# Values' products moved to the end of their slot, and the output's transpose moved between scores and subtraction, in four attentions

## The chip, the cores and the metric

The kernel runs on one core of a Trainium2 chip. The metric is the device time in microseconds. Three runs of the kernel before took 2060.56, 2056.49 and 2060.95 us, so the median is 2060.56 us. A further execution was recorded by the hardware profiler; it took 2061.37 us with a span of 2059.6 us, and every duration in this document comes from such a recorded execution.

## The reference, cut to what matters

The input is 32 sequences of 128 positions and 128 channels. Eight stages follow each other, each adding its result to x. Four of them hold an attention of 16 heads over 128 positions; the other four are an expert-choice network, a recurrence, a hashed mixture and a zone network. The change touches the attentions alone:

```python
# first (L0) and, with a mask, third attention (L2): 16 heads of 8 channels
scores = jnp.einsum('bhsd,bhtd->bhst', q, k) / jnp.sqrt(jnp.float32(d))
attn = jax.nn.softmax(scores, axis=-1)
out = jnp.einsum('bhst,bhtd->bhsd', attn, v)      # then reshaped, @ Wo + bo
# second (L1_ffn): 16 heads of 4 channels; its output goes to a router and a mixture
# fourth (L3): 32 softmaxes, two for each of 16 heads
diff_weights = a1 - lam * a2
attn_output = jnp.einsum('bhts,bhsd->bhtd', diff_weights, v)
```

## The kernel before, in words

`attention` (L131) is called four times, as a0, a1, a2 and a3. Each call walks over the 32 batches in steps; every engine has its own written list of calls for one step (`step_16` for the three calls with 16 score matrices, `step_32` for a3 with 32), and each engine executes its list strictly in the order written. The engines meet through semaphores. In one step different stages work on different batches: b+3 is normalised, b+2 is projected to queries, keys and values, b+1 has its keys spread out, b goes through its softmax, b-1 gets its values' products and b-2 its output projection.

The work on the engines, by the helper names of the code:

- `slot(b, u, p)` on TensorE calls `scores` (L645 to L685). It does two things in one mixed run of small matmuls of 32 rows each. It computes the scores of the following group of eight heads, position by position, for the maximum (L676). It also computes those of the present group again in the turned layout (L684). It waits for the maximum of the present group, and for the exponential of the group that used the same buffer before.
- `less_maximum` (L690) subtracts the maxima by matmuls of full size, and lets ScalarE's `exp` (L516) start.
- `maximum` (L354) on VectorE reduces the following group's scores, and starts as soon as the slot's matmuls are done.
- `values` (L704) multiplies the exponentials by the values: 16 matmuls written in fp32, each into 32 of the 128 output partitions; the trace has 32 instructions for them. ScalarE copies the result out of PSUM in `u_keep` (L522), and TensorE turns it in `turn_back` (L713).
- `o_turn` (L718) turns the divided output of a batch, `o_keep` (L526) copies that out, and `project` (L723 or L726) multiplies it by the output weights. In a1 `m_keep` (L531) and `route` (L731) follow.
- `stack` (L642 and L643) spreads the queries or keys over the 32-row groups with eight matmuls of full size. For the queries it waits for `qlo`, the low half that VectorE writes in `q_low` (L334, or L332 in a2). ScalarE copies the result in `k_keep` (L506) or `q_keep` (L511).

In `step_16` the TensorE list of one step is: slot 0, `x_turn`, `less_maximum` 0, (`route`), `turn_back`, `stack` of the keys, `dense`, slot 1, `less_maximum` 1, `o_turn`, `values`, `stack` of the queries, `project`. On VectorE the maximum of the group that slot 1 scored stands ahead of `k_low`, `q_low` and `v_bias` of batch b+2:

```python
                    if there(b, 1):
                        following(b, u, 1)
                    ...
                    elif there(b, 2):
                        lows(b + 2, u)
```

In `step_32` there are four slots a step. `values` stands twice: after slot 1's `turn_back`, ahead of a `stack` of keys, and after slot 3's `o_turn`, ahead of a `stack` of queries.

In steps 8 and later ScalarE also converts a piece of a later stage's weights at the end of a step (`high_of_weights`, L119): 16 pieces in a0, 8 in a1, 6 in a2.

Of the kernel before, what the change touches and what calls it, by code (L numbers as in the profile page):

```python
# [77 lines left out]
def wait(eng, sem, value):  # L78

    if isinstance(value, int) and value < 1:  # L80
        return
    eng.wait_ge(sem, value)
# [48 lines left out]
def attention(nc, m, name, nsub, hd, vd, scale, own, masked, differs, ends, sel, known, ahead=(), ahead_in=None,  # L131
# [7 lines left out]
    with ExitStack() as ctx:  # L139
# [62 lines left out]
        def there(b, d):  # L202

            return 0 <= b + d < B
# [3 lines left out]
        with nc.Block() as block:  # L208
# [270 lines left out]
            @block.scalar  # L479
            def _(act):  # L480
                act.preload_act_table(ACT.Exp)

                def x_keep(b, u):
                    act.wait_ge(xT_done, b + 1)
                    wait(act, q_done, b - 1)
                    wait(act, kv_done, b - 1)
                    act.activation(xnT[:, u, :], in_ps[:, 0, :], ACT.Copy).then_inc(xnT_ready, 1)

                def q_high(b, u):
                    wait(act, qstack, NH * (b - 1))  # L490
                    if masked:
                        act.wait_ge(qm_ready, b + 1)
                        act.activation(hi[:, u, 0, :], qm[:, u, :], ACT.Copy).then_inc(qhi, 1)
                        return
                    act.wait_ge(kv_done, b + 1)
                    act.activation(hi[:, u, 0, :], in_ps[:, 1, :], ACT.Identity, bias=m["col"][f"{name}_q"]).then_inc(qhi, 1)

                def k_high(b, u):
                    act.wait_ge(kv_done, b + 1)
                    wait(act, kstack, NH * (b - 1))  # L500
                    act.activation(hi[:, u, 1, :], in_ps[:, 2, :], ACT.Identity, bias=m["col"][f"{name}_k"]).then_inc(khi, 1)

                def k_keep(b, u, half):
                    act.wait_ge(kstack, NH * b + half + 1)
                    wait(act, st_done, NP * (b - 2) + 2 * (half + 1))
                    act.activation(kst[:, u, 4 * half:4 * half + 4, :], stack_ps[:], ACT.Copy).then_inc(kst_ready, 1)  # L506

                def q_keep(b, half):
                    act.wait_ge(qstack, NH * b + half + 1)
                    wait(act, st_done, NP * (b - 2) + 2 * (half + 1))  # L510
                    act.activation(qst[:, b % 2, 4 * half:4 * half + 4, :], stack_ps[:], ACT.Copy).then_inc(qst_ready, 1)  # L511

                def exp(b, u, p):
                    act.wait_ge(st_done, NP * b + p + 1)
                    wait(act, pv_done, NH * b + p // 2 - 1)
                    act.activation(pr[:, u if NH == 1 else p // 2, pair(p)], s_ps[:, pair(p)], ACT.Exp, scale=scale).then_inc(p_ready, 1)  # L516

                def u_keep(b, half):
                    n = NH * b + half
                    act.wait_ge(pv_done, n + 1)  # L520
                    wait(act, ut_done, n)
                    act.activation(u_sb[:], o_ps[:], ACT.Copy).then_inc(u_ready, 1)  # L522

                def o_keep(b, u):
                    act.wait_ge(oT_done, b + 1)
                    act.activation(oT[0:VW, u, :], out_ps[0:VW, 0, :], ACT.Copy).then_inc(oT_ready, 1)  # L526

                def m_keep(b, u):
                    act.wait_ge(y_done, b + 1)
                    act.wait_ge(mT_free, b + 1)  # L530
                    act.activation(mT[:, u, :], out_ps[:, 1, :], ACT.Identity, bias=m["col"]["a1_o"]).then_inc(mT_ready, 1)  # L531

                def highs(b, u):
                    if masked:
                        k_high(b, u)
                        q_high(b, u)
                    else:
                        q_high(b, u)
                        k_high(b, u)

                def step_16(b, u):
                    v = 1 - u
                    if own and there(b, -3):
                        m_keep(b - 3, v)
                    if there(b, 2):
                        x_keep(b + 2, u)
                    if there(b, 0):
                        exp(b, u, 0)
                    if there(b, 1):
                        k_keep(b + 1, v, 0)  # L550
                    if masked and there(b, 2):
                        k_high(b + 2, u)
                        q_high(b + 2, u)
                    elif there(b, 2):
                        highs(b + 2, u)
                    if there(b, 0):
                        exp(b, u, 1)
                    if there(b, -2):
                        o_keep(b - 2, u)
                    if there(b, -1):  # L560
                        u_keep(b - 1, 0)
                    if there(b, 2):
                        q_keep(b + 2, 0)
                    high_of_weights(act, m, split, b)

                def step_32(b, u):
                    v = 1 - u
                    if there(b, -1):
                        u_keep(b - 1, 0)
                    if there(b, 0):  # L570
                        exp(b, u, 0)
                    if there(b, 2):
                        highs(b + 2, u)
                    if there(b, 1):
                        k_keep(b + 1, v, 0)
                    if there(b, 0):
                        exp(b, u, 1)
                    if there(b, -1):
                        u_keep(b - 1, 1)
                    if there(b, 1):  # L580
                        k_keep(b + 1, v, 1)
                    if there(b, 0):
                        exp(b, u, 2)
                    if there(b, 2):
                        q_keep(b + 2, 0)
                    if there(b, 3):
                        x_keep(b + 3, v)
                    if there(b, 0):
                        exp(b, u, 3)
                    if there(b, -1):  # L590
                        o_keep(b - 1, v)
                    if there(b, 2):
                        q_keep(b + 2, 1)
                    high_of_weights(act, m, split, b)

                if NH == 1:
                    over_steps(act, step_16, -2, B + 3)
                else:
                    over_steps(act, step_32, -3, B + 1)

            @block.tensor
            def _(pe):
# [136 lines left out]
                def step_16(b, u):  # L739
                    v = 1 - u  # L740
                    if there(b, 0):
                        slot(b, u, 0)
                    if there(b, 2):
                        x_turn(b + 2, u)
                    if there(b, 0):
                        less_maximum(b, 0)
                    if own and there(b, -3):
                        route(b - 3, v)
                    if there(b, -2):
                        turn_back(b - 2, 0)  # L750
                    if there(b, 1):
                        stack(b + 1, v, True, 0)
                    if there(b, 2):
                        dense(b + 2, u)
                    slot(b, u, 1)
                    if there(b, 0):
                        less_maximum(b, 1)
                    if there(b, -2):
                        o_turn(b - 2, u)
                    if there(b, -1):  # L760
                        values(b - 1, v, 0)
                    if there(b, 2):
                        stack(b + 2, u, False, 0)
                    if there(b, -2):
                        project(b - 2, u)

                def step_32(b, u):
                    v = 1 - u
# [11 lines left out]
                        less_maximum(b, 1)  # L780
                    if there(b, -1):
                        turn_back(b - 1, 0)
                        values(b - 1, v, 1)
                    if there(b, 1):
                        stack(b + 1, v, True, 1)
                    if there(b, 0):
                        slot(b, u, 2)
                        less_maximum(b, 2)
# [8 lines left out]
                        less_maximum(b, 3)  # L797
                    if there(b, -1):
                        o_turn(b - 1, v)
                    if there(b, 0):  # L800
                        values(b, u, 0)
                    if there(b, 2):
                        stack(b + 2, u, False, 1)

                if NH == 1:
                    over_steps(pe, step_16, -2, B + 3)
# [1727 lines left out]
```

## Time and profile before

| what | before |
|---|---|
| median of three runs | 2060.56 us |
| profiled execution, its time | 2061.37 us |
| profiled execution, its span | 2059.6 us |
| TensorE busy (matmul) | 1693.8 us, 82% |
| VectorE busy | 1306.2 us, 63% |
| ScalarE busy | 1259.9 us, 61% |
| GpSimd busy | 506.5 us, 25% |
| `values` matmuls (L704), main group | 138.4 us in 4096 instructions |

Busy time says how long an engine had work in flight. A busy share of 82% does not say that TensorE sets the pace at each moment: matmuls overlap, and their ends are modelled. What sets the pace within a step is read from the timeline, from the start of one instruction to the start of the next, and from the idle time in brackets with the engine whose work ended it. The trace names a releaser in each such bracket; "issue" means that it shows none.

### The profile page before, as it was taken

Reading aid. Unit: us, or ns where it says so; the run is one execution under the profiler, and the core shown is the slowest. Engines: PE = TensorE matmul, PEld = TensorE weight load, DVE = VectorE, ACT = ScalarE, POOL = GpSimd, SP = SyncE. Lnnn points to the kernel's source line nnn. Section 1 sums busy time; section 2 is a strip of 40 time slices with the busy share of each in tenths; the row PEclk is TensorE's granted clock in tenths of the full one; section 3 lists DMA queues with packets and bytes.
Section 4 is the critical chain, followed back from the end, with each engine's and each line's share of the span. In section 5 each row is a group of like instructions: output and inputs, shape, how many; then the busy total and the mean of one; then the engine's idle time right before and its main releaser. Section 6 shows DMA issues by size and latency. Waiting matters only on the chain. (4 is left out here: it accounts for less than half of the span.)

```text
span 2059.6 us, 67844 instructions
## 1 busy us (share of the span) xinstructions
PE 1693.8 (82%) x27632; PEld 1298.0 (63%) x27632; DVE 1306.2 (63%) x3420; ACT 1259.9 (61%) x2248; POOL 506.5 (25%) x734
## 2 busy tenths in 40 slices
PE   3999657775577799969996888868879888897898
PEld 2888546662234688747774666644467777776787
DVE  3788467767423576544455777766757777776565
ACT  2898334442223688738983565546657777773788
POOL 1122134444202222228882111121120000003000
PEclk9999768896898899979998999998889999997899
DMA  7000000000000100000000000000020000000000
GB/s 292 9 3 3 1 1 2 1 2 0 2 3 2 63 3 3 3 1 2 2 2 1 2 2 2 2 2 1 1 84 3 3 3 3 3 3 1 12 18 18
DMA packets 10003, 29.11 MB, mean 14 GB/s; under 512 B 2122, under 2 KB 6619, under 8 KB 8548
## 3 DMA queue, kind: packets, MB, share of 16 engines
q1 hardware_dynamic: 9268, 21.95, 2.9%
q8 instruction: 226, 3.70, 0.8%
q10 hardware_dynamic: 432, 2.83, 0.3%
q14 instruction: 77, 0.63, 0.1%
HBM read 22.68 MB, written 2.10 MB: 12 GB/s over the span
## 5 line engine op out<-in xcount | busy, mean ns | idle before, releaser
L354 DVE TENSOR_REDUCE a_mx<-a_s 128x8 f16<-128x1024 f32 x320 | 391.0, 1222 | 201.6 <-PE a_s L676 201.1
L516 ACT ACTIVATE big<-a_s 128x1024 f32<-128x1024 f32 x256 | 262.4, 1025 | 90.7 <-PE a_s L690 90.0
L236 POOL COPY a_vx<-a_v 128x128 f32<-128x128 f32 (+1 forms) x128 | 35.7, 279 | 688.4 <-issue 651.1
L690 PE MATMUL a_s<-negident,a_mx 128*128 128x128 f16 x2560 | 199.1, 221 | 0.0
L690 PEld LDWEIGHTS a_s<-negident,a_mx 128*128 128x128 f16 x2560 | 160.1, 100 | 22.6 <-issue 0.6
L1288 POOL TENSOR_TENSOR m_h_lo<-m_h,m_h_hi 128x512 f16<-128x512 f32 x128 | 145.7, 1161 | 56.1 <-ACT m_h_hi L1276 34.6
L676 PE MATMUL a_s<-a_kst,a_qst 32*128 32x128 f16 x2560 | 128.7, 218 | 28.7 <-ACT big L516 24.8
L704 PE MATMUL a_o<-big,a_vx 128*32 128x128 f32 x4096 | 138.4, 276 | 0.0
L676 PEld LDWEIGHTS a_s<-a_kst,a_qst 32*128 32x128 f16 x2560 | 74.7, 93 | 90.8 <-issue 62.9
L1313 DVE SCALAR_TENSOR_TENSOR x_all<-m_z_ps,m_wgt_s,x_all 128x128 f32<-128x128 f32 x256 | 72.1, 344 | 90.8 <-PE m_z_ps L1244 90.4
L684 PE MATMUL a_s<-a_qst,a_kst 32*128 32x128 f16 x2560 | 128.0, 218 | 0.7 <-DVE a_mx L354 0.6
L511 ACT ACTIVATE a_qst<-a_stack 128x512 f16<-128x512 f32 x160 | 95.4, 596 | 41.5 <-PE a_stack L643 41.5
L522 ACT ACTIVATE a_u<-a_o 128x512 f32<-128x512 f32 x160 | 95.4, 596 | 36.0 <-PE a_o L704 36.0
L704 PEld LDWEIGHTS a_o<-big,a_vx 128*32 128x32 f32 x4096 | 104.0, 109 | 16.9 <-issue 5.4
L713 PE MATMUL a_out<-mats,a_u 128*128 128x128 f32 x640 | 98.9, 277 | 14.9 <-issue 12.0
L2235 DVE SCALAR_TENSOR_TENSOR z_h_lo<-z_h,z_w_all,z_h_hi 128x512 f16<-128x512 f32 x96 | 72.1, 751 | 55.6 <-ACT z_h_hi L2214 53.7
L1271 ACT ACTIVATE m_h<-m_h_ps,cols 128x512 f32<-128x512 f32 x128 | 85.2, 688 | 34.0 <-PE m_h_ps L1232 34.0
L506 ACT ACTIVATE a_kst<-a_stack 128x512 f16<-128x512 f32 x160 | 96.1, 600 | 8.7 <-PE a_stack L643 6.9
L1516 POOL TENSOR_TENSOR big<-e_h,big 128x512 f16<-128x512 f32 x64 | 74.4, 1163 | 82.2 <-ACT big L1642 80.1
L1639 ACT ACTIVATE e_h<-e_h_ps 128x512 f32<-128x512 f32 x64 | 38.2, 597 | 85.1 <-PE e_h_ps L1685 82.5
L1242 PE MATMUL m_z_ps<-pool,m_h_hi 128*128 128x128 f16 x512 | 89.0, 219 | 1.5 <-POOL m_h_lo L1288 1.1
L1244 PE MATMUL m_z_ps<-pool,m_h_lo 128*128 128x128 f16 x512 | 89.0, 219 | 0.0
(353 smaller groups left out, 5449.1 us busy)
## 6 DMA issues: line engine op xcount, KB each, us to landing
pool<-in_e_w SPq DMA_DIRECT2D x2, 2048.0 KB, 10.3
ctxT<-in_ctxT ACTq DMA_DIRECT2D x1, 2048.0 KB, 9.3
x_all<-in_x SPq DMA_DIRECT2D x4, 512.0 KB, 12.7
pool<-in_m_w SPq DMA_DIRECT2D x2, 1024.0 KB, 6.0
pool<-in_z_wa SPq DMA_DIRECT2D x1, 2048.0 KB, 8.0
pool<-in_z_wb SPq DMA_DIRECT2D x1, 2048.0 KB, 12.5
out<-z_o SPq DMA_DIRECT2D x32, 64.0 KB, 1.5
mats<-in_mats SPq DMA_DIRECT2D x1, 1472.0 KB
```

Of the source, the lines that this page charges most:

```text
L354: dve.tensor_reduce(mx[:, p % 2, :], s_ps[:, pair(p)].rearrange("p i j t -> p (i j) t"), AX.X, ALU.max).then_inc(mx_ready, 1)
L506: act.activation(kst[:, u, 4 * half:4 * half + 4, :], stack_ps[:], ACT.Copy).then_inc(kst_ready, 1)
L511: act.activation(qst[:, b % 2, 4 * half:4 * half + 4, :], stack_ps[:], ACT.Copy).then_inc(qst_ready, 1)
L516: act.activation(pr[:, u if NH == 1 else p // 2, pair(p)], s_ps[:, pair(p)], ACT.Exp, scale=scale).then_inc(p_ready, 1)
L522: act.activation(u_sb[:], o_ps[:], ACT.Copy).then_inc(u_ready, 1)
L676: last = pe.matmul(s_ps[:, i, j, :], qst[r, u, c, :], kst[r, u, c, :], start=first, stop=True, skip_group_check=True)
L684: pe.matmul(s_ps[:, i, j, :], kst[r, u, c, :], qst[r, u, c, :], start=first, stop=False, skip_group_check=True)
L690: last = pe.matmul(s_ps[:, i, j, :], mx[:, p % 2, 4 * n + j:4 * n + j + 1].broadcast_to([P, P]), m["negident"][:], start=False, stop=True, ...
L704: last = pe.matmul(o_ps[W * i:W * i + W, jj, :], vx[:, u, h // 2 if differs else h, :], pr[:, u if NH == 1 else half, i, jj, :], start=Tru ...
L713: last = pe.transpose(out_ps[:, jj, :], u_sb[:, jj, :], m["mat"]["ident"])
L1242: pe.matmul(z_ps[:, e % 2, i, :], h_hi[:, e % 4, f, t], w2_hi[:, e, f, :], start=(f == 0), stop=False)
L1288: nc.gpsimd.tensor_tensor(h_lo[:, e % 4, f, :], h[:, e % 2, f, :], h_hi[:, e % 4, f, :], ALU.subtract).then_inc(hlo_ready, 1)
```

## The change

In the lists of one step the calls are reordered; no instruction is added or removed, and no wait is added. In `step_16` on TensorE, `o_turn` moves from behind `less_maximum` 1 to ahead of it, and `values` moves from ahead of the queries' `stack` to behind `project`, the last place of the step, with slot 0 of the next step after it. On ScalarE, `o_keep` moves ahead of `exp` 1, and `u_keep` moves behind `q_keep` and `high_of_weights`. In `step_32` both `values` change places with the `stack` that followed them, and on ScalarE `k_keep` of the second half moves ahead of `u_keep`.

```diff
@@ step_16, ScalarE
+                    if there(b, -2):
+                        o_keep(b - 2, u)
                     if there(b, 0):
                         exp(b, u, 1)
-                    if there(b, -2):
-                        o_keep(b - 2, u)
-                    if there(b, -1):
-                        u_keep(b - 1, 0)
                     if there(b, 2):
                         q_keep(b + 2, 0)
                     high_of_weights(act, m, split, b)
+                    if there(b, -1):
+                        u_keep(b - 1, 0)
@@ step_32, ScalarE
+                    if there(b, 1):
+                        k_keep(b + 1, v, 1)
                     if there(b, -1):
                         u_keep(b - 1, 1)
-                    if there(b, 1):
-                        k_keep(b + 1, v, 1)
@@ step_16, TensorE
                     slot(b, u, 1)
+                    if there(b, -2):
+                        o_turn(b - 2, u)
                     if there(b, 0):
                         less_maximum(b, 1)
-                    if there(b, -2):
-                        o_turn(b - 2, u)
-                    if there(b, -1):
-                        values(b - 1, v, 0)
                     if there(b, 2):
                         stack(b + 2, u, False, 0)
                     if there(b, -2):
                         project(b - 2, u)
+                    if there(b, -1):
+                        values(b - 1, v, 0)
@@ step_32, TensorE
                     if there(b, -1):
                         turn_back(b - 1, 0)
-                        values(b - 1, v, 1)
                     if there(b, 1):
                         stack(b + 1, v, True, 1)
+                    if there(b, -1):
+                        values(b - 1, v, 1)
...
                     if there(b, -1):
                         o_turn(b - 1, v)
+                    if there(b, 2):
+                        stack(b + 2, u, False, 1)
                     if there(b, 0):
                         values(b, u, 0)
-                    if there(b, 2):
-                        stack(b + 2, u, False, 1)
```

## Rows read from the trace of the kernel before

**Rows 1.** Windows: stretch, its length, busy us per engine (instructions), granted clock, DMA, GB/s.
```profile
35.00:225.00 190.00, 182.94 (x3511) 153.37 (x3509) 148.28 (x338) 156.20 (x301) 42.51 (x98) 1.00 0.10 40
670.00:890.00 220.00, 195.88 (x3584) 163.02 (x3584) 139.76 (x327) 166.71 (x330) 52.81 (x135) 0.95 0.05 17
1160.00:1420.00 260.00, 220.84 (x3307) 149.69 (x3305) 181.42 (x517) 145.48 (x255) 35.57 (x82) 0.97 0.01 2
1580.00:1880.00 300.00, 262.10 (x5500) 214.09 (x5500) 226.63 (x554) 218.85 (x375) 28.50 (x75) 0.99 0.01 3
```

**Rows 2.** Waits in a0, 60 to 210 us: who for whom, total us, times, longest.
```profile
PEld a_stack L642 <- DVE a_lo L334: 5.4, 27, 0.2
PEld a_s L676 <- ACT a_kst L506: 4.8, 27, 0.2
```

**Rows 3.** Timeline of a0: start, duration, engine, line, operation, count, idle before and releaser.
```profile
101.29 0.09 PEld L676 LDWEIGHTS a_s<-a_kst,a_qst 32*128 32x128 f16 x2 [0.18 <-ACT a_kst L506]
...
101.73 1.23 DVE L354 TENSOR_REDUCE a_mx<-a_s 128x8 f16<-128x1024 f32 x1 [0.63 <-PE a_s L676]
...
102.29 1.02 ACT L516 ACTIVATE big<-a_s 128x1024 f32<-128x1024 f32 x1
102.29 0.81 PEld L704 LDWEIGHTS a_o<-big,a_vx 128*32 128x32 f32 x32
102.30 1.08 PE L704 MATMUL a_o<-big,a_vx 128*32 128x128 f32 x32
102.88 0.34 DVE L334 SCALAR_TENSOR_TENSOR a_lo<-a_in,cols,a_hi 128x128 f16<-128x128 f32 x1
...
103.30 0.10 PEld L642 LDWEIGHTS a_stack<-a_hi,sel_q 128*128 128x128 f16 x1 [0.20 <-DVE a_lo L334]
...
103.44 0.60 ACT L522 ACTIVATE a_u<-a_o 128x512 f32<-128x512 f32 x1
...
103.77 0.44 PE L726 MATMUL a_out<-mats,a_oT 128*128 128x128 f32 x2
...
104.13 0.09 PEld L676 LDWEIGHTS a_s<-a_kst,a_qst 32*128 32x128 f16 x2
...
104.98 0.27 ACT L487 ACTIVATE a_xnT<-a_in 128x128 f32<-128x128 f32 x1
...
106.85 0.09 PEld L676 LDWEIGHTS a_s<-a_kst,a_qst 32*128 32x128 f16 x2 [0.18 <-ACT a_kst L506]
```

**Rows 4.** Timeline of a1, from a slot 0 to `route`.
```profile
786.11 0.09 PEld L676 LDWEIGHTS a_s<-a_kst,a_qst 32*128 32x128 f16 x2
...
786.29 0.36 ACT L531 ACTIVATE a_mT<-a_out,cols 128x128 f32<-128x128 f32 x1
...
787.00 0.30 PEld L731 LDWEIGHTS a_o<-router_w,a_mT 128*128 128x128 f32 x2
```

**Rows 5.** Timeline of a2, the queries' stack and the next slot 0.
```profile
1257.09 0.10 PEld L642 LDWEIGHTS a_stack<-a_hi,sel_q 128*128 128x128 f16 x1 [0.56 <-DVE a_lo L332]
...
1257.83 0.59 PE L661 MATMUL a_s<-a_nbq,identb 128*128 128x512 bf16 x2
```

**Rows 6.** Timeline of a3, from one turn_back to the next.
```profile
1700.05 0.63 PE L713 MATMUL a_out<-mats,a_u 128*128 128x128 f32 x4 [0.35 <-issue]
...
1700.60 1.08 PE L704 MATMUL a_o<-big,a_vx 128*32 128x128 f32 x32
...
1701.62 0.23 PE L642 MATMUL a_stack<-a_hi,sel4x_k 128*128 128x128 f16 x1
...
1702.17 0.23 PE L676 MATMUL a_s<-a_kst,a_qst 32*128 32x128 f16 x2
...
1702.96 0.61 PE L713 MATMUL a_out<-mats,a_u 128*128 128x128 f32 x4
...
1703.40 0.22 PE L642 MATMUL a_stack<-a_hi,sel4x_q 128*128 128x128 f16 x1
```

**Rows 7.** Timeline of a3 near its end, values directly ahead of scores.
```profile
1865.87 1.08 PE L704 MATMUL a_o<-big,a_vx 128*32 128x128 f32 x32
...
1866.88 0.09 PEld L676 LDWEIGHTS a_s<-a_kst,a_qst 32*128 32x128 f16 x2 [0.20 <-issue]
```

## The prediction

> **What bounds the kernel now.** I read the busy table by stages first. The four attentions take about 190, 220, 260 and 300 us of the span and TensorE is busy 85 to 96% of each, with a granted clock of 0.95 to 1.00 (its 2.4 GHz level nearly throughout) [rows 1]. That makes TensorE look like the bound, but the list of waits in a0 shows that each step has two places where TensorE stands still for another engine: the queries' stack waits for VectorE's low half, and the next slot 1 waits for ScalarE's copy of the keys [rows 2]. Each occurs 27 times in 150 us, once a step. So the pace is a loop over three engines, and it is read from start to start in the timeline.
>
> Call T1 the start of slot 1 and T0 that of the next slot 0. In a0 T1 is 101.29, T0 is 104.13 and the next T1 106.85: halves of 2.84 and 2.72 us, a step of 5.56 us [rows 3].
> - T1 to T0. The slot's scores release the maximum at T1+0.44; it takes 1.23 us. Behind it on VectorE stands q_low, which starts at T1+1.59, ends at 103.22, and lets the queries' stack start at 103.30, that is T1+2.01. Stack to project takes 0.47 (103.30 to 103.77), project to slot 0 takes 0.36 (to 104.13). Sum 2.01+0.47+0.36 = 2.84. Over the same time TensorE issues the values from 102.30 on, for 0.81 us by their weight loads, to 103.11: they lie inside the wait for VectorE, and only 0.20 us of idle time is left of it [rows 3].
> - T0 to T1 runs over the subtraction, exp 0 and k_keep on ScalarE, which releases slot 1 after 0.18 us of idle TensorE [rows 3]. It starts anew from T0, so what delays T0 delays the step.
>
> **The change, part by part.** *step_16, values behind project.* The anchor of the chain is VectorE: maximum and q_low depend on slot 1 alone, not on the values. So in the new order the queries' stack still starts at T1+2.01, with nothing but slot, o_turn and subtraction ahead of it. The 0.81 us of values no longer fill that wait; the wait for q_low should grow from 0.20 to about 1.0 us, and the values come after it, between project and slot 0. What is queued behind the waiting stack is project, values, and the whole next step, so everybody waits.
>
> The price of values followed by another form: from the first matmul of values to the first of the stack 1.02 us (1700.60 to 1701.62), and, in one of the late steps of a3 where no stack stands between, 1.01 us from values to scores (1865.87 to 1866.88, 0.20 of it idle) [rows 6, 7]. That second row is the very pair that the change makes, so I take 1.01. Its bounds: 0.81, the issue alone, if the last matmuls drain under the next ones [rows 3]; and 1.08, with the full modelled end [rows 3]. Project to values I take as project to scores, 0.36.
> - a0: 2.01+0.47+0.36+1.01 = 3.85 in place of 2.84, +1.01 us a step. The pattern needs values, a waiting stack and a slot 1, so steps 1 to 29: 29 x 1.01 = 29.3 us.
> - a1 has the same chain: also 29 x 1.01 = 29.3 us.
> - a2: stack to slot 0 is 0.74 us (1257.09 to 1257.83), as slot 0 there begins with full-size mask matmuls, and the stack waits for VectorE even with the values in place (0.56 idle in weight loads) [rows 5]. With the a0 figures the new way is 0.47+0.36+1.01 = 1.84, +1.10 a step: 29 x 1.10 = 31.9 us.
>
> The Trainium skill (TensorE: Matmul & The Clock Gate, "The mechanism") says that matmuls keep program order from start to end and only weight loads may be pulled ahead. By that rule the values behind a waiting stack can't slip into its gap and the sum stands at 29 x 1.01; if they could, a0's term would be near zero. No row of before shows a ready matmul behind a waiting one, so this is for the run to show.
>
> *step_16, u_keep last on ScalarE.* The values' copy started 1.14 us after their first matmul (103.44 against 102.30) [rows 3]; with values 1.01 us ahead of slot 0 it starts at T0+0.14 and ends at T0+0.74. In a0 and a2 the next ScalarE call is x_keep, which started at T0+0.85 (104.98) anyway [rows 3]: nothing added (bounds 0 and 0.1 a step). In a1 m_keep comes first. It started at T0+0.18 and route followed at T0+0.89 [rows 4]; it now starts at 0.74 and lasts 0.36, so route starts at about T0+1.10, 0.2 us later, and turn_back and the keys' stack behind it. In the eight steps with a weight piece ScalarE was late already, so 29-8 = 21 steps: 4.2 us (bounds 0 and 29 x 0.4 = 11.6 if m_keep's and x_keep's delays both reach k_keep).
>
> *step_16, o_turn ahead of the subtraction, o_keep ahead of exp 1.* The subtraction and exp 1 come later by one transpose, below the 0.36 us of project, the nearest longer product. Exp 1 ran from T1+1.00 to T1+2.02 [rows 3] and is needed at T0, now T1+3.85: 1.8 us of cover. Its cost is 0 (bounds 0 and 0.36 x 29 a call if that cover were gone); the gain of an earlier project is 0 too, as project stands behind the stack.
>
> *step_32.* Here no wait sits between: the stacks' inputs are a step old. turn_back to values takes 0.55, values to stack 1.02, stack to slot 2 0.55: 2.12 us. In the new order turn_back to stack is 0.44 (1702.96 to 1703.40), stack to values 0.55 like stack to scores, values to scores 1.01: 2.00 [rows 6, 7]. That is -0.11 a step; for the second values (behind o_turn) the same sum gives no difference. 31 steps: -3.4 us. Bounds: -6.5, if the second exchange gains as much, and +6, if the later u_keep, which now ends about when turn_back of the second half wants it, holds that up by 0.2.
>
> The Trainium skill (TensorEngine Tiling, "Key Properties") says that a change of tiling mode drains the engine. The 0.20 us idle between values and scores agrees [rows 7]. By its count of mode changes alone every step has one fewer and this change is a gain; that is rival F below, worked out from the rows.
>
> **Sum:** 29.3 + 29.3 + 4.2 + 31.9 - 3.4 = +91.3 us on the profiled execution's 2061.4 us (span 2059.6, 1.8 around it): 2152.7, rounded to 2152. The profiled execution lies 0.8 us above the median of 2060.56, which I leave in.
>
> **Rivals.**
> - *D, the drain is hidden.* Values before scores cost only their issue, 0.81. Then 0.81 x 58 + 0.90 x 29 - 3.4 = 69.7 us, and 2131 us (with route's delay gone too). For: both are tiled forms. Against: the 0.20 idle [rows 7].
> - *S, ScalarE becomes late in the other half.* If u_keep holds up x_keep and exp 0 by 0.3 us more in each of 87 steps, 26 us come on top: 2178 us. Against: T0+0.74 lies 0.1 us before x_keep's old start. 
> - *F, fewer changes of form count and the wait does not.* The place is the wait at the queries' stack: if its release came from the values' drain (103.11 plus 0.20 is 103.31, the very time at which it starts) and not from VectorE, the stack would move up with it. A step of the first three calls would then save one change of form of 0.20 us, 87 x 0.20 = 17.4, and with a3's 3.4 the time is 2061.4-20.8 = 2041 us. It decides if q_low ended by about T1+1.2. Against it: q_low ends at T1+1.93 behind the maximum, and in a2 the stack waits on although the values are long through [rows 3, 5].
> - *N, no change.* The losses and gains cancel within 0.2%, which is 4 us and what a measurement of this kernel can tell from no change. That would need a wait of 1 us a step elsewhere that the delay absorbs; the idle times of 0.18 us [rows 2] are too small.
>
> **How the numbers follow.** Main case 0.76 (own range 2140 to 2165: 1.01 moved by 0.07 on 87 steps is 6 us, the a1 term's bounds -4 and +7, a3's -3 and +9), D 0.12, S 0.06, F 0.04, N 0.02. Faster 0.04, same 0.02, slower 0.94. The range takes in D and half of S: 2124 to 2174.
>
> **What would show it.** In the changed profile: the wait of L642 for a_lo near 1.0 us in each step of a0 and a1 and about 1.3 in a2; values (L704) starting 0.36 us behind project, and slot 0 1.01 us behind their first matmul; a0's step 6.57 us in place of 5.56; maximum and q_low unmoved against T1; route 0.2 us later against T0 in a1; a3's length within 7 us of before. The prediction is wrong if L642 starts before q_low's end, if matmuls of L704 run in its wait, or if T0 to T1 shrinks by what T1 to T0 gains.

## Result and the profile after

The changed kernel took 2142.14 us (median of four runs, 2139.55 to 2147.68) against 2060.76 us before (median of four): a ratio of 1.0396, with a 95% interval of 1.037 to 1.0423. The profiled execution took 2144.21 us with a span of 2142.4 us, 82.8 us more than before. The forecast was 2152 us.

The page of the changed kernel, engines over the whole span:

```profile
span 2142.4 us, 67844 instructions
PE 1705.0 (80%) x27632; PEld 1307.6 (61%) x27632; DVE 1300.9 (61%) x3420; ACT 1275.1 (60%) x2248; POOL 499.7 (23%) x734
```

The same instructions, with nearly the same busy time, in a longer span: what grew is waiting. The longest wait of TensorE in a0 of the changed kernel, 60 to 240 us (who for whom, total, times, longest):

```profile
PEld a_stack L642 <- DVE a_lo L334: 28.2, 27, 1.0
```

Before, it was 5.4 us in 27 times [rows 2]; now it is 28.2 us in 27 times. The timeline of one step of a0 in the changed kernel, answering [rows 3]:

```profile
103.53 0.09 PEld L676 LDWEIGHTS a_s<-a_kst,a_qst 32*128 32x128 f16 x2 [0.18 <-ACT a_kst L506]
...
103.98 1.22 DVE L354 TENSOR_REDUCE a_mx<-a_s 128x8 f16<-128x1024 f32 x1 [0.77 <-PE a_s L676]
...
105.12 0.34 DVE L334 SCALAR_TENSOR_TENSOR a_lo<-a_in,cols,a_hi 128x128 f16<-128x128 f32 x1
...
105.51 0.10 PEld L642 LDWEIGHTS a_stack<-a_hi,sel_q 128*128 128x128 f16 x1 [1.04 <-DVE a_lo L334]
...
105.97 0.44 PE L726 MATMUL a_out<-mats,a_oT 128*128 128x128 f32 x2
...
106.34 0.81 PEld L704 LDWEIGHTS a_o<-big,a_vx 128*32 128x32 f32 x32
...
107.35 0.09 PEld L676 LDWEIGHTS a_s<-a_kst,a_qst 32*128 32x128 f16 x2 [0.20 <-issue]
...
110.07 0.09 PEld L676 LDWEIGHTS a_s<-a_kst,a_qst 32*128 32x128 f16 x2 [0.18 <-ACT a_kst L506]
```

With T1 = 103.53: q_low starts at T1+1.59, as before; the stack starts at T1+1.98 after 1.04 us of idle TensorE; project follows 0.46 us later, the values 0.37 us later, and slot 0 (107.35) 1.01 us after those. T1 to T0 is 3.82 us in place of 2.84. T0 to the next T1 (110.07) is 2.72 us, as before. No matmul of L704 lies in the gap of 1.04 us.

The four attentions, each from the start of its first to that of its last maximum (the answer for L354 in a window; count, ns min/median/max, first to last start), first before, then after:

```profile
L354 DVE TENSOR_REDUCE a_mx<-a_s x64: 1206/1225/1226, 39.6 to 215.3; 128x8 f16<-128x1024 f32 x64
L354 DVE TENSOR_REDUCE a_mx<-a_s x64: 1223/1225/1226, 682.7 to 868.6; 128x8 f16<-128x1024 f32 x64
L354 DVE TENSOR_REDUCE a_mx<-a_s x64: 1223/1225/1226, 1101.1 to 1369.8; 128x8 f16<-128x1024 f32 x64
L354 DVE TENSOR_REDUCE a_mx<-a_s x128: 1211/1223/1226, 1517.2 to 1867.3; 128x8 f16<-128x1024 f32 x128
```

```profile
L354 DVE TENSOR_REDUCE a_mx<-a_s x64: 1223/1224/1226, 39.5 to 243.5; 128x8 f16<-128x1024 f32 x64
L354 DVE TENSOR_REDUCE a_mx<-a_s x64: 1223/1225/1226, 713.1 to 930.1; 128x8 f16<-128x1024 f32 x64
L354 DVE TENSOR_REDUCE a_mx<-a_s x64: 1224/1225/1226, 1166.3 to 1466.1; 128x8 f16<-128x1024 f32 x64
L354 DVE TENSOR_REDUCE a_mx<-a_s x128: 1210/1224/1227, 1615.7 to 1950.6; 128x8 f16<-128x1024 f32 x128
```

| stage | before, us | after, us | difference | forecast | step before, after |
|---|---|---|---|---|---|
| a0 | 175.7 | 204.0 | +28.3 | +29.3 | 5.55, 6.53 |
| a1 | 185.9 | 217.0 | +31.1 | +33.5 | 5.89 or 6.11, 7.01 |
| a2 | 268.7 | 299.8 | +31.1 | +31.9 | 8.55, 9.67 |
| a3 | 350.1 | 334.9 | -15.2 | -3.4 | 10.88 or 11.39, 10.58 or 10.69 |
| all else | 1079.2 | 1086.7 | +7.5 | 0 | |

So the first three attentions lost 90.5 us, close to their 94.7; a3 gained far more than forecast; and 7.5 us appeared that the sum did not have.

### The profile page after: what moved, and what is told of

It reads as the page before. It is cut to its first block and busy times, and to the rows that moved or that the text cites. A ratio compares the mean times of both kernels' runs of the same rounds, so it can differ in the third digit from the quotient of the medians.

```text
span 2142.4 us, 67844 instructions
## 1 busy us (share of the span) xinstructions
PE 1705.0 (80%) x27632; PEld 1307.6 (61%) x27632; DVE 1300.9 (61%) x3420; ACT 1275.1 (60%) x2248; POOL 499.7 (23%) x734
## 5 line engine op out<-in xcount | busy, mean ns | idle before, releaser
L354 DVE TENSOR_REDUCE a_mx<-a_s 128x8 f16<-128x1024 f32 x320 | 391.4, 1223 | 288.4 <-PE a_s L676 288.3
L516 ACT ACTIVATE big<-a_s 128x1024 f32<-128x1024 f32 x256 | 262.4, 1025 | 57.7 <-PE a_s L690 57.6
L690 PEld LDWEIGHTS a_s<-negident,a_mx 128*128 128x128 f16 x2560 | 172.5, 102 | 14.3 <-issue 0.4
L676 PE MATMUL a_s<-a_kst,a_qst 32*128 32x128 f16 x2560 | 129.1, 219 | 19.2 <-ACT big L516 14.7
L704 PE MATMUL a_o<-big,a_vx 128*32 128x128 f32 x4096 | 139.2, 277 | 0.0
L642 PE MATMUL a_stack<-a_hi,sel_q 128*128 128x128 f16 x384 | 56.0, 226 | 100.2 <-DVE a_lo L334 58.3
L676 PEld LDWEIGHTS a_s<-a_kst,a_qst 32*128 32x128 f16 x2560 | 74.5, 93 | 90.9 <-issue 75.3
L713 PE MATMUL a_out<-mats,a_u 128*128 128x128 f32 x640 | 101.3, 281 | 16.1 <-issue 12.0
L704 PEld LDWEIGHTS a_o<-big,a_vx 128*32 128x32 f32 x4096 | 104.6, 110 | 14.7 <-issue 0.6
L642 PEld LDWEIGHTS a_stack<-a_hi,sel_q 128*128 128x128 f16 x384 | 36.0, 99 | 117.2 <-DVE a_lo L334 69.5
## 6 DMA issues: line engine op xcount, KB each, us to landing
pool<-in_e_w SPq DMA_DIRECT2D x2, 2048.0 KB, 10.2
```

Of the source, the lines that this page charges most:

```text
L354: dve.tensor_reduce(mx[:, p % 2, :], s_ps[:, pair(p)].rearrange("p i j t -> p (i j) t"), AX.X, ALU.max).then_inc(mx_ready, 1)
L642: pe.matmul(stack_ps[:, blk, :], w[:, 0, c, :], hi[:, u, int(which), :], start=True, stop=False)
L676: last = pe.matmul(s_ps[:, i, j, :], qst[r, u, c, :], kst[r, u, c, :], start=first, stop=True, skip_group_check=True)
L690: last = pe.matmul(s_ps[:, i, j, :], mx[:, p % 2, 4 * n + j:4 * n + j + 1].broadcast_to([P, P]), m["negident"][:], start=False, stop=True, ...
L704: last = pe.matmul(o_ps[W * i:W * i + W, jj, :], vx[:, u, h // 2 if differs else h, :], pr[:, u if NH == 1 else half, i, jj, :], start=Tru ...
L713: last = pe.transpose(out_ps[:, jj, :], u_sb[:, jj, :], m["mat"]["ident"])
```

## Experiments

Each was profiled once and compared with the kernel before on the same chip. Attention times are from first to last maximum in the timeline, and steps are from the first maximum of one step to that of the next. For runs with one or two executions no ratio is given.

**The step_32 part alone** (on before):

```diff
 step_32, TensorE          | step_32, ScalarE
-values(b - 1, v, 1)       | -u_keep(b - 1, 1)
 stack(b + 1, v, True, 1)  |  k_keep(b + 1, v, 1)
+values(b - 1, v, 1)       | +u_keep(b - 1, 1)
...
-values(b, u, 0)
 stack(b + 2, u, False, 1)
+values(b, u, 0)
```

> Before with the step_32 part of the change alone (both stack/values exchanges on TensorE, k_keep ahead of u_keep on ScalarE). Theory: the two parts are independent, and the fourth attention's whole gain (first to last maximum 350.1 us before, 334.9 after) comes from this part: a3 334 to 336 us, steps of 10.7 and 10.6 us in place of 11.4 and 10.9, time 14 to 16 us below before. Rival: a3 gained from something carried over from the first three attentions (state of the weights' conversion, transfers), then a3 stays near 350 us and the time within 4 us of before; my own forecast's term said -3.4.

Measured: 2043.85 us, ratio 0.9922 (0.9904 to 0.994); a3 334.8 us with steps of 10.69 and 10.57. This half of the change makes the kernel 15.8 us faster, by itself. The rival falls.

**The step_16 part alone** (on before; the other hunks of the diff):

> Before with the step_16 part alone. Theory: a0, a1, a2 last as in the changed kernel (204, 217 and 300 us from first to last maximum), a3 350 us as before; time 95 to 99 us above before. Rival, that the parts interact: the sum of this and the step_32 part misses the full change's +81 by over 5 us.

Measured: 2163.06 us, of two runs, against 2059.67: +103.4. The attentions last 203.2, 217.0, 299.7 and 350.0 us, as in the changed kernel and in the one before. The time itself lies above the 95 to 99 us that I had expected. By the medians the two parts sum to 103.4-15.8 = +87.6 where the full change has +81.4, which misses by 6.2 and so by more than the 5 that I had set. An interaction is not shown by it: by the spans of the profiled executions (2159.0 and 2042.0 against 2059.6) they sum to 99.4-17.6 = 81.8 where the full change has 82.8, by the attentions to 89.5-16.2 = 73.3 where it has 75.3, and executions of one kernel lie up to 9 us apart. Part of that scatter is the stretch between a0 and a1, which holds no attention code and took 466 to 472 us in the ten profiles. I do not explain it.

**q_low ahead of the maximum in a0 and a1** (on the changed kernel):

```diff
 step_16, VectorE
+if not masked and there(b, 2):
+    q_low(b + 2, u)
 if there(b, 1):
     following(b, u, 1)
...
-    lows(b + 2, u)
+    k_low(b + 2, u)
+    v_bias(b + 2, u)
```

> The changed kernel with q_low moved ahead of the maximum on VectorE in step_16 of a0 and a1 (a2 untouched). Theory that the loss is the wait for q_low behind the 1.23 us maximum: the stack starts at about T1+1.27 in place of 1.98, T1 to T0 falls from 3.82 to about 3.1 (then bound by TensorE's own list or by the delayed maximum), the a0 step from 6.53 to 5.8, the a1 step from 7.01 to 6.3: some 40 us less than the changed kernel. Rival, that values cost their 1.0 us at the new place whatever the stack waits for (drains on both sides, a copy that comes late): the steps stay within 0.1 us of 6.53 and 7.01.

Measured: 2096.3 us in one run, 45.8 below the changed kernel's median; the a0 step is 5.73 us, the a1 step 6.18, a2 stays at 9.67. The timeline of a0 (this kernel's lines 645, 679 and 707 are the others' 642, 676 and 704):

```profile
113.62 0.09 PEld L679 LDWEIGHTS a_s<-a_kst,a_qst 32*128 32x128 f16 x2 [0.18 <-ACT a_kst L509]
...
114.39 0.35 DVE L334 SCALAR_TENSOR_TENSOR a_lo<-a_in,cols,a_hi 128x128 f16<-128x128 f32 x1 [0.92 <-ACT a_hi L504]
114.66 1.22 DVE L354 TENSOR_REDUCE a_mx<-a_s 128x8 f16<-128x1024 f32 x1
...
114.80 0.10 PEld L645 LDWEIGHTS a_stack<-a_hi,sel_q 128*128 128x128 f16 x1 [0.24 <-DVE a_lo L334]
...
115.63 0.81 PEld L707 LDWEIGHTS a_o<-big,a_vx 128*32 128x32 f32 x32
...
116.64 0.09 PEld L679 LDWEIGHTS a_s<-a_kst,a_qst 32*128 32x128 f16 x2 [0.20 <-issue]
```

The stack now starts at T1+1.18 and everything behind it moves up by the same 0.80 us: project, values, and slot 0 at T1+3.02. TensorE's work and its order are those of the changed kernel. So 0.80 of the lost 0.98 us a step was the wait behind the 1.23 us maximum. The values still take 1.01 us at the new place (115.63 to 116.64), but the step is now only 0.17 us longer than before (5.73 against 5.56), so they are not a loss by themselves. The rival falls. The kernel before with q_low first was not run: what that move is worth with the values in their old place stays open.

**o_turn and o_keep alone** (on before):

```diff
 step_16, TensorE       | step_16, ScalarE
+o_turn(b - 2, u)       | +o_keep(b - 2, u)
 less_maximum(b, 1)     |  exp(b, u, 1)
-o_turn(b - 2, u)       | -o_keep(b - 2, u)
```

> Before with only o_turn ahead of the subtraction and o_keep ahead of exp 1 in step_16; values and u_keep stay. Theory: costs and gains nothing, since exp 1 has cover and the stack waits for VectorE: steps 5.55, 5.9/6.1 and 8.55 us each within 0.06, time within 4 us of before. Rival: exp 1, 0.2 us later, or the transpose between forms costs on the path: +0.1 to 0.2 us a step, 9 to 17 us.

Measured: 2061.18 us in one run, against 2059.67 with runs of 2058.21 to 2064.42. The steps are 5.59, 5.93 or 6.14, and 8.55. That is 0.04 us a step in a0 and a1, some 2 us, and nothing in a2. The move costs almost nothing, as forecast, but the 0.04 tells something. The timeline:

```profile
101.50 0.09 PEld L676 LDWEIGHTS a_s<-a_kst,a_qst 32*128 32x128 f16 x2 [0.18 <-ACT a_kst L506]
...
102.54 0.81 PEld L704 LDWEIGHTS a_o<-big,a_vx 128*32 128x32 f32 x32
...
103.09 0.34 DVE L334 SCALAR_TENSOR_TENSOR a_lo<-a_in,cols,a_hi 128x128 f16<-128x128 f32 x1
...
103.56 0.10 PEld L642 LDWEIGHTS a_stack<-a_hi,sel_q 128*128 128x128 f16 x1 [0.20 <-DVE a_lo L334]
```

q_low ends at 103.43, but the stack starts only at 103.56, which is the values' start plus 1.02. In the changed kernel the stack started 0.05 us after q_low's end (105.46 to 105.51). Here, and by the same arithmetic in the kernel before (102.30+1.01 = 103.31 against q_low's 103.22+0.05 = 103.27 [rows 3]), the values' drain releases the stack, by 0.03 to 0.08 us. The bracket names VectorE in both.

**One exchange of step_32 alone** (on before; the queries' stack ahead of values(b, 0)):

```diff
 step_32, TensorE
-values(b, u, 0)
 stack(b + 2, u, False, 1)
+values(b, u, 0)
```

> Before with one exchange alone: in step_32 the queries' stack ahead of values(b, 0). Theory that a3's gain beyond 0.1 us a step is ScalarE's: q_keep of that stack can run earlier, so u_keep and exp 0 behind it start at 1.0 to 1.1 us after slot 0 in place of 1.60 in steps with a weight piece and 1.08 in others; exp 0 gates slot 1 and, over q_high, q_low and finish on VectorE, turn_back and slot 2. Steps 11.39 to about 10.8 and 10.88 to about 10.7; a3 350.1 to 338 to 340 us, time -10 to -12. Rival, my forecast's view that only changes of form on TensorE count: this exchange gives nothing, 350 us.

Measured: 2045.04 us in one run, 15.3 below before; a3 337.7 us, steps 10.79 and 10.68. The steps are as expected, and the rival falls: this exchange carries 12.4 of a3's 15.3 us. The time fell by 3 us more than the 10 to 12 expected, outside the attention. The other exchange, with k_keep's move, is left with 2.9 us, where the forecast had 3.4 for it.

**u_keep later on ScalarE alone** (on before; TensorE's list untouched):

```diff
 step_32, ScalarE
-u_keep(b - 1, 0)
 exp(b, u, 0)
 highs(b + 2, u)
+u_keep(b - 1, 0)
```

> Before with an edit on ScalarE alone: in step_32 u_keep(b-1, 0) behind exp 0 and the highs. TensorE's list is untouched. Theory of ScalarE's queue: exp 0 no longer waits for u_keep, so in steps with a weight piece it starts 0.5 us earlier (11.39 to 10.9 us), in the others 0.1 us (10.88 to 10.8), unless the copies wait longer behind it; a3 some 8 to 10 us shorter. Rival, forms on TensorE: a3 unchanged at 350 us within 1.

Measured: 2050.09 us in one run; a3 339.9 us, steps 10.90 and 10.79: 0.49 us less in a step with a weight piece and 0.09 in one without. So a change in ScalarE's queue alone gives the larger part of a3's gain, 10.2 us. What the previous run has beyond this one is 0.11 us a step, and the timelines further down give that to TensorE.

**finish ahead of the lows as well** (step_32 part, u_keep later, and on VectorE):

```diff
 step_32, VectorE
+finish(b - 2, u)
 lows(b + 2, u)
-finish(b - 2, u)
```

> The step_32 part of the change on before, with u_keep(b-1, 0) as in the run above and, on VectorE, finish(b-2) ahead of the lows, so that x_done no longer stands behind q_low, k_low and v_bias, which wait for ScalarE's highs. Theory that turn_back waits for x_done: turn_back 0.6 us earlier after slot 1, the 0.44 us wait at it gone, steps about 10.0 us, a3 315 to 320 us, time 2024 to 2030. Rival, that VectorE's maximum behind the lows gates slot 2 at the same time: steps within 0.15 us of 10.6, time 2040 to 2044.

Measured: 2028.76 us, ratio 0.9853 (0.9836 to 0.9869); a3 319.0 us, steps of 10.1. The timeline of a3:

```profile
1750.91 0.29 DVE L382 TENSOR_TENSOR x_all<-a_out,a_xb 128x128 f32<-128x128 f32 x1
...
1751.26 0.23 PE L676 MATMUL a_s<-a_kst,a_qst 32*128 32x128 f16 x2
...
1751.54 0.35 DVE L334 SCALAR_TENSOR_TENSOR a_lo<-a_in,cols,a_hi 128x128 f16<-128x128 f32 x1 [0.33 <-ACT a_hi L501]
...
1752.05 0.66 PE L713 MATMUL a_out<-mats,a_u 128*128 128x128 f32 x4
```

turn_back (L713) starts 0.79 us after slot 1 and without idle time ahead of it. Before it started 1.40 us after slot 1 (rows below) with 0.45 idle. With the step_32 part alone and with u_keep's move alone it was still 1.39 to 1.40 us with the same idle time, so of the three edits in this run it is finish that removed it. That wait, which the profile calls "issue" and gives no releaser, was for finish on VectorE (L382), which stood behind the lows, and these wait for ScalarE's a_hi.

**mask_rows ahead of the maximum in a2 as well**:

```diff
 step_16, VectorE
+if masked and there(b, 1):
+    mask_rows(b + 1, v)
 following(b, u, 0)
...
-if masked and there(b, 1):
-    mask_rows(b + 1, v)
```

> The run above with, on VectorE in step_16, mask_rows(b+1) ahead of the maximum of slot 0 in a2. Theory that slot 1 of a2 waits for the mask rows behind maximum and divide (0.71 us idle in the trace): slot 1 comes 0.5 to 0.7 us earlier after slot 0, a2's steps 8.55 to about 7.95, a2 268 to 249 us, time 2006 to 2012. Rival: the maximum, pushed back by some 0.2 to 1.1 us of mask rows, delays mask_any and dense by as much and a2 stays within 5 us of 268 or grows.

Measured: 2011.7 us, ratio 0.9757 (0.9735 to 0.9778); a2 246.0 us, steps mostly 7.78. Slot 1 of a2 begins with the mask matmuls (L661). In the previous run they waited for the mask rows (1105 to 1364 us; who for whom, total, times, longest):

```profile
PE a_s L661 <- DVE a_nbk L315: 18.9, 29, 1.5
```

In this run that wait is gone, and slot 1 follows slot 0 after 3.70 us where it took 4.58 in the kernel before, more than the 0.5 to 0.7 us expected. It is the fault of step_16 again: work that TensorE waits for stood behind a maximum. Of the 22.0 us gained in a2 the time shows 17; 5 went again between a2 and a3 (152.1 us in place of 147.2), which I do not explain. This kernel beats the one before by 2.4% and the changed one by 6%.

## Why the prediction was right, and where it was not

**The loss in step_16.** The path, the wait and the price held; one reading, the 2.01 us below, did not. The anchor: q_low stays at T1+1.59. The wait for q_low: forecast about 1.0 us in a0 and a1 and 1.3 in a2, measured 1.04 in a0 and, in a2, 1.44:

```profile
1309.77 0.10 PEld L642 LDWEIGHTS a_stack<-a_hi,sel_q 128*128 128x128 f16 x1 [1.44 <-DVE a_lo L332]
```

The price of values in front of scores, 1.01 us, was met to the hundredth (106.34 to 107.35), with the same 0.20 us idle as in [rows 7]; rival D, the hidden drain, is out. The a0 step was forecast at 6.57 and came at 6.53. The few hundredths have a cause: the stack now starts at T1+1.98 and not T1+2.01. The 2.01 was read as VectorE's time. In the run with o_turn alone the values' drain sets the stack's start, and by the same arithmetic it did so before, where the two releases lay within 0.04 us of each other. Rival F had named that very tie and was wrong only in its consequence: without the values in front, the stack gains 0.03 us and not a whole change of form, since q_low stands right behind. Rival S is out as well, since T0 to T1 stayed at 2.72 us, and so is N.

That matmuls stay in program order (the Trainium skill, TensorE: Matmul & The Clock Gate, "The mechanism") is what this trace shows too: the values, which ran at T1+1.01 before, did not enter a gap of 1.04 us behind the waiting stack. A change of tiling mode that drains (the Trainium skill, TensorEngine Tiling (Array Packing), "Key Properties") agrees with the 0.20 us between values and slot 0; counting such changes alone would have forecast a gain where 90 us were lost.

**a1's later route.** Forecast: route at T0+1.10 in place of 0.89, 0.2 us in 21 steps. The changed kernel's timeline of a1:

```profile
832.93 0.10 PEld L676 LDWEIGHTS a_s<-a_kst,a_qst 32*128 32x128 f16 x2 [0.20 <-issue]
...
833.07 0.60 ACT L522 ACTIVATE a_u<-a_o 128x512 f32<-128x512 f32 x1 [0.86 <-PE a_o L704]
...
833.56 0.36 ACT L531 ACTIVATE a_mT<-a_out,cols 128x128 f32<-128x128 f32 x1
...
833.98 0.39 PE L731 MATMUL a_o<-router_w,a_mT 128*128 128x8 f32 x2
```

u_keep starts at T0+0.14, as worked out, but m_keep follows its start by 0.49 us and not by the 0.60 of its duration, so route came at T0+1.05 (matmul), 0.11 us later than the 0.94 of before. The steps of a1 grew by 1.12 us (5.89 to 7.01) and, with a weight piece, by 0.90 (6.11 to 7.01), where 1.21 and 1.01 were forecast: right in kind and some 2 us too large in all. No run moves this u_keep alone, so its share is read from the timeline only.

**The step that failed: a3's term.** The prediction said "for the second values (behind o_turn) the same sum gives no difference" and put a3 at -3.4 us, with -6.5 as the far bound. It was -15.2. (Its first exchange, 2.12 against 2.00, is 0.12 us and not the 0.11 written; the runs gave 0.10 to 0.11.) Two things were wrong in it, and a third was overlooked beside it.
- I added up TensorE's list alone. Here is a step with a weight piece in the kernel before:

```profile
1772.84 0.28 PE L718 MATMUL a_out<-mats,a_on 128*128 128x128 f32 x1
...
1773.05 1.08 PE L704 MATMUL a_o<-big,a_vx 128*32 128x128 f32 x32
...
1774.61 0.23 PE L676 MATMUL a_s<-a_kst,a_qst 32*128 32x128 f16 x2
1774.72 0.60 ACT L511 ACTIVATE a_qst<-a_stack 128x512 f16<-128x512 f32 x1 [0.49 <-PE a_stack L643]
...
1775.21 0.62 ACT L119 ACTIVATE pool<-pool 128x512 f16<-128x512 f32 x1
1775.73 0.59 ACT L522 ACTIVATE a_u<-a_o 128x512 f32<-128x512 f32 x1
1776.21 1.03 ACT L516 ACTIVATE big<-a_s 128x1024 f32<-128x1024 f32 x1
...
1777.49 0.23 PE L676 MATMUL a_s<-a_kst,a_qst 32*128 32x128 f16 x2 [0.53 <-ACT big L516]
...
1778.51 0.28 DVE L382 TENSOR_TENSOR x_all<-a_out,a_xb 128x128 f32<-128x128 f32 x1
...
1778.89 0.63 PE L713 MATMUL a_out<-mats,a_u 128*128 128x128 f32 x4 [0.45 <-issue]
```

  ScalarE idles 0.49 us for the queries' stack, and then q_keep, the weight piece and u_keep stand ahead of exp 0, which starts 1.60 us after slot 0 and holds slot 1 up by 0.53 us. The same in the changed kernel:

```profile
1828.07 0.28 PE L718 MATMUL a_out<-mats,a_on 128*128 128x128 f32 x1
...
1828.19 0.22 PE L642 MATMUL a_stack<-a_hi,sel4x_q 128*128 128x128 f16 x1
...
1829.35 0.60 ACT L511 ACTIVATE a_qst<-a_stack 128x512 f16<-128x512 f32 x1
1829.74 0.10 PEld L676 LDWEIGHTS a_s<-a_kst,a_qst 32*128 32x128 f16 x2 [0.20 <-issue]
1829.83 0.64 ACT L119 ACTIVATE pool<-pool 128x512 f16<-128x512 f32 x1
...
1830.35 0.61 ACT L522 ACTIVATE a_u<-a_o 128x512 f32<-128x512 f32 x1
1830.82 1.05 ACT L516 ACTIVATE big<-a_s 128x1024 f32<-128x1024 f32 x1
...
1832.13 0.23 PE L676 MATMUL a_s<-a_kst,a_qst 32*128 32x128 f16 x2
```

  q_keep now runs before slot 0, since its stack comes ahead of the values, and exp 0 starts 1.08 us after slot 0. Slot 0 to slot 1 falls from 2.88 us (1774.61 to 1777.49) to 2.39 (1829.74 to 1832.13). The moved stack was a gain for ScalarE more than for TensorE, and the two runs above put numbers to it: ScalarE 0.49 us (0.09 without a weight piece), and TensorE's second exchange 0.10 to 0.11. That second part I had as zero: o_turn to stack is 0.12 us (1828.07 to 1828.19) and o_turn to values 0.21 (1772.84 to 1773.05), which my sum took as equal, and o_turn to slot 0 falls from 1.77 us to 1.67. With 0.11 for the first exchange, 11.39-0.49-0.11-0.11 = 10.68 and 10.88-0.09-0.11-0.11 = 10.57, where 10.69 and 10.58 were measured.
- I wrote that the four attentions take 190, 220, 260 and 300 us [rows 1]. Those were the lengths of my windows, not the attentions'. a3 lasts 350 us, so its step is 10.9 to 11.4 us, and my window began 63 us late. 16 steps of a3 also carry a weight piece (L119), which the prediction left out, and the waits of a3 list 24.8 us in 50 times in which the scores (L676) sat idle until exp (L516) was through.
- The bracket "issue" at turn_back was taken as nothing. It was the wait for finish. It did not make the miss, as turn_back starts 1.40 us after slot 1 before and 1.39 after the change.

**What the sum did not have.** +7.5 us lie outside the attentions' first and last maxima. Part of it is the drain at an attention's end, looked at here for a1: from the last maximum (868.6 before, 930.1 after) to the last route matmul took 11.6 us before and 15.5 after:

```profile
L731 PE MATMUL a_o<-router_w,a_mT x8: 228/266/362, 868.9 to 880.2; 128*128 128x8 f32 x8
```

```profile
L731 PE MATMUL a_o<-router_w,a_mT x10: 256/277/379, 925.1 to 945.6; 128*128 128x8 f32 x10
```

The stretch of 930 to 942 us has a granted clock of 0.81, between the two levels, where 868.6 to 880 had 1.00. The run with o_turn alone tells the two causes apart. It has the values in their old place and yet a granted clock of 0.81 from 872.1, its last maximum, to 883.6:

```profile
L731 PE MATMUL a_o<-router_w,a_mT x8: 228/320/379, 872.5 to 885.4; 128*128 128x8 f32 x8
```

That is 13.3 us. So about 1.7 of the 3.9 us go with the lower clock, and about 2.2 are left for the order; that they lie on the path from project over values and copy to turn_back, which nothing covers in the last steps, is argued and not shown. From the last maximum of a1 to the first of a2 all seven kernels without the step_16 part take 230.0 to 232.5 us and the three with it 236.2 to 237.3. The stretches from a0 to a1 and from a2 to a3 are 2.2 us longer each. The first of these lies within the scatter told above; the second is 2.2 to 2.3 us longer in both other kernels with the step_16 part too. How much of them is the attention's end stays open.

Together: 94.7 forecast for a0 to a2 and 90.5 measured (4.2 too much), 11.8 too little gained in a3, and 7.5 missing outside give 91.3-4.2-11.8+7.5 = 82.8. The total landed 10 us from the forecast partly by luck, as the misses had opposite signs.

## What to carry to other kernels

Ask of a moved block what it covered, not only what it costs: values issued while VectorE reduces were nearly free, and behind the wait they cost 1 us a step. When two lists of calls are exchanged, redo the sum on every engine that reads either result; in a3 the gain came from ScalarE getting its input earlier. And work on which the bottleneck waits should not stand in an in-order queue behind work that lasts long or starts late. Against the kernel without the move, q_low ahead of the maximum gave back 46 us and mask_rows ahead of the maximum 17; finish ahead of the lows, which wait for ScalarE, gave 15 together with u_keep's move.

## What was unexpected in the hardware's rows

- The releaser in a bracket is not proof where two releases are close: the 0.20 us put down to VectorE ahead of the stack is there also where q_low was done 0.13 us before the stack started (ended 103.43, stack at 103.56). The start kept its distance of 1.02 us to the values, so their drain is what it waited for.
- Values to whatever comes next is 1.01 to 1.02 us each time: to full-size stacks (1700.60 to 1701.62), to 32-row scores (106.34 to 107.35). Between these two forms it makes no difference which follows.
- The next ScalarE copy can start before the last has ended: u_keep (0.60 us) and m_keep start 0.49 us apart, u_keep and exp 0 in a3 0.47 us apart. Sums of durations on that engine overstate a queue by about 0.1 us a call.
